# Stage steps divided at two seams, GpSimd's weight jobs in pieces, causal masks as quarter products

## The diff under test

Each mLSTM step is divided into parts (0 to 3, given as a second argument), and each engine issues in a part what it listed there. `run` puts the parts of steps 0 and 1 between window steps 9, 10 and 11, and those of steps 8 and 9 between causal steps 0 to 4; the feed-forward's steps 0 to 2 each stand one place later among causal steps 33 to 36. GpSimd's splitting of weights is done by columns in two or four pieces and the rotary tables in four, each at the end of a step of its own. In the causal stage, the mask of a half (64 columns of identity by 256) is put in by two 64x64 quarter products in place of one 128x128 product.

```diff
-def split_weights(pool, t, name, layer):
+def split_weights(pool, t, name, layer, part=0, parts=1):
...
+    n = w.shape[-1]
+    cols = slice(n * part // parts, n * (part + 1) // parts)
+    pool.tensor_copy(hi[:, cols], w[:, cols]).then_inc(t["s_split"], 1)
+    pool.wait_ge(t["s_split"], done - 2 * (parts - part - 1) - 1)
+    pool.tensor_tensor(lo[:, cols], w[:, cols], hi[:, cols].bitcast(F32), ALU.subtract).then_inc(t["s_split"], 1)
...
# mlstm, scalar
-        def step(i):
-            if live(i, 0, N):
+        def step(i, parts):
+            if 0 in parts and live(i, 0, N):
                 norm_rstd(act, nm, eps, i)
                 input_norm(i)
...
-            if live(i, 0, N):
+            if 1 in parts and live(i, 0, N):
                 turned(i)
...
# mlstm, tensor
-        def step(i):
-            if live(i, 1, N):
+        def step(i, parts):
+            if 1 in parts and live(i, 1, N):
                 decay_logs(i - 1, 0)
-            if live(i, 0, N):
+            if 1 in parts and live(i, 0, N):
                 turn(i)
...
-            if live(i, 0, N):
+            if 2 in parts and live(i, 0, N):
                 sums(i)
-            if live(i, 1, N):
+            if 3 in parts and live(i, 1, N):
                 output(i - 1)
...
# mlstm, vector
+            if 2 in parts and live(i, 0, N):
                 forget_gate(i)
                 input_gate(i)
                 log_forget(i)
...
# mlstm, gpsimd
-            if i == 2:
+            if 2 in parts and i in (1, 2):
                 pool.wait_ge(t["s_layers"], t["layers_loaded"])
-                split_weights(pool, t, "wqkv", 0)
-            if i == 4:
-                t["make_tables"](pool, 0)
-            if i == 6:
-                split_weights(pool, t, "w1", 0)
+                for part in (2 * i - 2, 2 * i - 1):
+                    split_weights(pool, t, "wqkv", 0, part, 4)
+            if 2 in parts and 3 <= i < 7:
+                t["make_tables"](pool, 0, ((i - 3) // 2,), ("sin" if i % 2 == 0 else "cos",))
+            if 2 in parts and i == 7:
+                for part in range(2):
+                    split_weights(pool, t, "w1", 0, part, 2)
...
# causal, tensor
                 for s in range(2):
-                    pe.matmul(ps_score[:, s, :], t["ident16"][:], t["causal16"][:, 0:LH // 2, :], start=True,
-                              stop=False, skip_group_check=True)
+                    for e in range(2):
+                        at, rows = e ^ s, slice(e * SEQ, (e + 1) * SEQ)
+                        pe.matmul(ps_score[at * SEQ:(at + 1) * SEQ, s, :], t["ident16"][rows, rows],
+                                  t["causal16"][rows, 0:LH // 2, :], start=True, stop=False, skip_group_check=True)
...
# feed-forward, gpsimd: from ahead of the step's own work to behind it
-            if i == 3 and layer == 0:
-                pool.wait_ge(t["s_raw"], 32)
-                split_weights(pool, t, "wqkv", 1)
-            if i == 5 and layer == 0:
-                split_weights(pool, t, "w1", 1)
-            if i == 7 and layer == 0:
-                t["make_tables"](pool, 1)
...
+            if layer == 0 and i == 3:
+                pool.wait_ge(t["s_raw"], 32)
+            if layer == 0 and 3 <= i < 7:
+                split_weights(pool, t, "wqkv", 1, i - 3, 4)
+            if layer == 0 and 4 <= i < 8:
+                t["make_tables"](pool, 1, ((i - 4) // 2,), ("sin" if i % 2 == 1 else "cos",))
+            if layer == 0 and 7 <= i < 9:
+                split_weights(pool, t, "w1", 1, i - 7, 2)
...
 def run(window, mlstm, causal, ffn):
-    for i in range(10):
+    for i in range(9):
         window(i)
-    mlstm(0)
+    mlstm(0, (0,))
+    window(9)
+    mlstm(0, (1,))
     window(10)
+    mlstm(0, (2, 3))
+    mlstm(1, (0,))
     window(11)
-    for i in range(1, 9):
-        mlstm(i)
+    mlstm(1, (1, 2, 3))
+    for i in range(2, 8):
+        mlstm(i, (0, 1, 2, 3))
+    mlstm(8, (1,))
     causal(0, 0)
-    mlstm(9)
+    mlstm(8, (2,))
     causal(0, 1)
+    mlstm(8, (3,))
+    mlstm(9, (0,))
+    causal(0, 2)
+    mlstm(9, (1,))
+    causal(0, 3)
+    mlstm(9, (2,))
     for layer in range(DEPTH):
-        for i in range(2 if layer == 0 else 3, 32):
+        for i in range(4 if layer == 0 else 3, 32):
             causal(layer, i)
-        for i in range(3):
-            causal(layer, 32 + i)
-            if i < 2:
-                ffn(layer, i)
+        causal(layer, 32)
+        causal(layer, 33)
+        ffn(layer, 0)
+        causal(layer, 34)
         causal(layer, 35)
+        ffn(layer, 1)
+        causal(layer, 36)
         ffn(layer, 2)
-        causal(layer, 36)
```

More of the change, by code:

```diff
@@ L101 @@
 XPARTS = ((0, 1), (1, 2), (2, 4), (4, 8))
-def split_weights(pool, t, name, layer):
+def split_weights(pool, t, name, layer, part=0, parts=1):
     w, hi, lo, done = t[name], t[f"{name}_hi"][layer], t[f"{name}_lo"][layer], t["split"][name, layer]
-    pool.tensor_copy(hi[:], w[:]).then_inc(t["s_split"], 1)
-    pool.wait_ge(t["s_split"], done - 1)
-    pool.tensor_tensor(lo[:], w[:], hi[:].bitcast(F32), ALU.subtract).then_inc(t["s_split"], 1)
+    n = w.shape[-1]
[3 more added lines that the diff above has]
+    pool.tensor_tensor(lo[:, cols], w[:, cols], hi[:, cols].bitcast(F32), ALU.subtract).then_inc(t["s_split"], 1)
 class Norm:
@@ L529, in mlstm @@
     N = GROUPS
+    LAST = N + 1
     NB = 3
@@ L588, in sync @@
     def sync(sp):
-        def step(i):
+        def step(i, parts):
+            if 0 not in parts or i > N:
+                return
             if i == 0:
@@ L761, in output_norm, with step @@
                                bias=yshift[:, j:j + 1], scale=ny.rstd[:, j:j + 1]).then_inc(s_y, 1)
-        def step(i):
-            if live(i, 0, N):
+        def step(i, parts):
+            if 0 in parts and live(i, 0, N):
                 norm_rstd(act, nm, eps, i)
                 input_norm(i)
-            if live(i, 2, N):
+            if (0 if i == LAST else 1) in parts and live(i, 2, N):
                 squares(i - 2)
-            if live(i, 0, N):
+            if 1 in parts and live(i, 0, N):
                 turned(i)
-            if live(i, 2, N):
+            if 1 in parts and live(i, 2, N):
                 head_rms(i - 2)
-            if live(i, 1, N):
+            if 1 in parts and live(i, 1, N):
                 decays(i - 1, 0)
@@ L776, in step @@
                 lower_bound(i - 1)
-            if live(i, 0, N):
+            if 2 in parts and live(i, 0, N):
                 forget(i)
-            if live(i, 2, N):
+            if 2 in parts and live(i, 2, N):
                 norm_rstd(act, ny, eps, i - 2)
@@ L911, in step @@
                 log_forget(i)
-            if live(i, 1, N):
+            if 2 in parts and live(i, 1, N):
                 weights(i - 1, 0)
                 weights(i - 1, 1)
-            if live(i, 0, N):
+            if 2 in parts and live(i, 0, N):
                 running_max(i)
@@ L936, in residual, with step @@
             pool.tensor_tensor(x, x, hn[:].rearrange("p (h j) d -> p j h d", j=GT), ALU.add).then_inc(s_x, 1)
-        def step(i):
-            if i == 0:
+        def step(i, parts):
+            if 0 in parts and i == 0:
                 pool.wait_ge(t["s_consts"], 16)
@@ L1240, in vector, with make_tables @@
         return step
-    def make_tables(pool, layer):
+    def make_tables(pool, layer, halves=(0, 1), kinds=("cos", "sin")):
         cos, sin = c("rot")[:, 0:2 * LHD], c("rot")[:, 2 * LHD:4 * LHD]
@@ L1250, in make_tables @@
         wait(pool, s_rsin, 2 * N * layer)
-        for n in range(2):
+        for n in halves:
             heads = slice(n * LH, (n + 1) * LH)
-            pool.tensor_tensor(costab[:, heads, :], over(part(cos, n)), over(qks[:, n, :]), ALU.mult).then_inc(s_tab, 1)
-            for lo, hi in ((0, HT), (HT, 0)):
+            if "cos" in kinds:
+                pool.tensor_tensor(costab[:, heads, :], over(part(cos, n)), over(qks[:, n, :]),
+                                   ALU.mult).then_inc(s_tab, 1)
+            for lo, hi in ((0, HT), (HT, 0)) if "sin" in kinds else ():
                 pool.tensor_tensor(sintab[:, heads, lo:lo + HT], over(part(sin, n)[:, lo:lo + HT]),
@@ L1595, in build @@
                 t[f"{name}_{part}"] = [shared(f"{name}_{part}0", [P, n], F32R)]
-        t["split"] = {("wqkv", 0): 2, ("w1", 0): 4, ("wqkv", 1): 6, ("w1", 1): 8}
+        t["split"] = {("wqkv", 0): 8, ("w1", 0): 12, ("wqkv", 1): 20, ("w1", 1): 24}
         t["s_layers"], t["s_split"], t["s_made"], t["s_consts"] = (
```

## What the kernel has to compute

```python
def reference(x, ctx, ...):
    x = x + attn(layernorm(x), ...)              # stage "window": 16 heads of 8, five places
    x = x + xattn(layernorm(x), ctx, ctx, ...)   # stage "mlstm": 4 heads of 32
    x = x + ffn(layernorm(x), ...)               # two layers, each "causal" and then "ffn"
    return x

def _layer(x, wqkv, qs, ksc, wo, lg, lb, w1, b1, w2, b2):
    q, k, v = split(shift_token(x) @ wqkv, 3)
    q, k = rotary_xpos(l2norm(q) * qs, l2norm(k) * ksc)
    sim = einsum("bhwid,bhwjd->bhwij", q * 8.0, k)
    attn = softmax(where(causal, sim, -max))
    x = x + (attn @ v) @ wo
    h = layernorm(shift_token(x)) * lg + lb
    a, g = split(h @ w1 + b1, 2)
    return x + (a * gelu(g)) @ w2 + b2
```

## The kernel as it stood

| | value |
|---|---|
| median of 3 runs | 842.68 us |
| the profiled execution | 841.58 us, span 839.5 us |
| TensorE (PE) busy | 758.9 us, 90% |
| VectorE (DVE) busy | 666.6 us, 79% |
| GpSimd (POOL) busy | 549.2 us, 65% |
| ScalarE (ACT) busy | 495.3 us, 59% |
| chain that ended last | GpSimd 34%, issue 20%, TensorE 20%, VectorE 7%, ScalarE 4% |

### Its profile

How to read it: one execution, slowest core, us unless ns; L and a number is a source line. 1 busy time by engine, 2 the same in 40 slices (tenths; PEclk the granted TensorE clock), 3 DMA queues, 4 the chain that set the end, 5 groups by cost and what they waited for, 6 DMA issues and landing times.

```text
span 839.5 us, 23857 instructions
## 1 busy us (share of the span) xinstructions
PE 758.9 (90%) x8912; PEld 585.4 (70%) x8920; DVE 666.6 (79%) x1488; ACT 495.3 (59%) x1156; POOL 549.2 (65%) x570
## 2 busy tenths in 40 slices
PE   4899759989769999999997899999999999986996
PEld 1455438778646787887885678767788878865885
DVE  2798645877559999999997498689999999973894
ACT  4665214556437777777775443477777777753441
POOL 3688631453248888888886346288888888853450
PEclk9999755555559999999999799999999999986999
DMA  9300001112000000000000000000000000000011
GB/s 290 56 1 1 0 1 27 41 37 78 6 0 2 2 3 2 2 3 3 2 3 2 2 1 1 1 2 3 2 3 3 2 2 2 3 2 1 26 38 38
DMA packets 27840, 14.59 MB, mean 17 GB/s; under 512 B 17792, under 2 KB 25088, under 8 KB 27728
## 3 DMA queue, kind: packets, MB, share of 16 engines
q1 hardware_dynamic: 27056, 12.32, 5.6%
q10 hardware_dynamic: 672, 0.76, 0.3%
HBM read 10.97 MB, written 2.10 MB: 16 GB/s over the span
## 4 chain that ended last, share of the span: by engine, by line
POOL 34%; issue 20%; PE 20%; DVE 7%; ACT 4%; POOLq 1%; DVEq 0%; ACTq 0%
POOL c_rot L1282 11%; POOL c_rsum L1292 10%; POOL c_pnorm L1273 7%; PE ps L1385 4%; PE ps L685 3%; PE ps L1360 3%; PE ps L1361 2%; PE ps L1362 2%; POOL c_ssc L1267 2%; POOL X L936 1%; DVE f_h L1464 1%; PE ps L1394 1%; DVE yn_stats L129 1%; PE ps L1118 1%; PE ps L1046 1%
## 5 line engine op out<-in xcount | busy, mean ns | idle before, releaser
L1292 POOL TENSOR_TENSOR c_rsum<-c_rcos,c_rsin 128x512 f32<-128x512 f32 x128 | 161.1, 1280 | 19.6 <-DVE c_rsin L1200 19.6
L1282 POOL TENSOR_TENSOR c_rot<-c_rsum,c_inv 128x512 f32<-128x512 f32 x128 | 130.8, 1043 | 7.4 <-ACT c_inv L1154 3.8
L1199 DVE TENSOR_TENSOR c_rcos<-ps,c_costab 128x512 f32<-128x512 f32 x128 | 87.9, 686 | 30.0 <-ACT c_sq L1129 29.5
L1020 PE MATMUL ps<-wqkv_hi,c_x_hi 128*128 128x512 f32 x192 | 88.5, 461 | 9.8 <-DVE c_x_lo L1226 9.4
L1273 POOL TENSOR_TENSOR c_pnorm<-c_prob,c_sinv 128x512 f32<-128x512 f32 x64 | 66.7, 1042 | 39.6 <-DVE c_sinv L1239 39.6
L1129 ACT ACTIVATE c_sq<-ps 128x512 f32<-128x512 f32 x128 | 75.4, 590 | 26.0 <-PE ps L1022 22.5
L1200 DVE TENSOR_TENSOR c_rsin<-ps,c_sintab 128x512 f32<-128x512 f32 x128 | 87.1, 680 | 0.0
L1135 ACT ACTIVATE c_qkT<-ps 128x512 f32<-128x512 f32 x128 | 76.1, 595 | 3.3 <-PE ps L1106 3.3
L1231 DVE TENSOR_REDUCE c_ss<-c_sq 128x16 f32<-128x1024 f32 x64 | 77.3, 1209 | 0.0
L1021 PE MATMUL ps<-wqkv_lo,c_x_hi 128*128 128x512 f32 x192 | 77.1, 402 | 0.0
L1022 PE MATMUL ps<-wqkv_hi,c_x_lo 128*128 128x512 f32 x192 | 77.1, 401 | 0.0
(11 more groups left out here) (189 smaller groups left out, 1926.1 us busy)
## 6 DMA issues: line engine op xcount, KB each, us to landing
b_ctxT<-in_ctxT SPq DMA_DIRECT2D x8, 256.0 KB, 3.2
ctxpad<-in_ctx SPq DMA_DIRECT2D x32, 64.0 KB, 2.6
out<-Y SPq DMA_DIRECT2D x8, 256.0 KB, 2.3
wqkv<-in_wqkv SPq DMA_DIRECT2D x2, 768.0 KB, 8.2
w<-in_w SPq DMA_DIRECT2D x2, 341.0 KB, 5.8
X<-in_x SPq DMA_DIRECT2D x2, 256.0 KB, 4.7
X<-in_x SPq DMA_DIRECT2D x1, 512.0 KB, 8.4
lwo<-in_lwo SPq DMA_DIRECT2D x2, 256.0 KB, 6.1
```

What stands on the lines that cost most here:

```text
L1020: pe.matmul(out, x_hi[:, g % 2, :], w_hi[:, cols], start=True, stop=False)
L1199: dve.tensor_tensor(rcos[:, heads], qk[:, heads], costab[:, heads], ALU.mult).then_inc(s_rcos, 1)
L1282: pool.tensor_tensor(rot[:, heads], rsum[:, heads], inv[:, heads].unsqueeze(2).broadcast_to([P, LH, LHD]), ALU.mult).then_inc(s_rot, 1)
L1292: pool.tensor_tensor(rsum[:, heads], rcos[:, heads], rsin[:, heads], ALU.add).then_inc(s_rsum, 1)
```

## Forecast, written ahead of the run

The prediction took TensorE to be the limit in the causal stage. From 842.7 us it took 7 (first seam), 8 (second seam), 6 (masks) and 2 (GpSimd pieces, later feed-forward): about 820 us, 806 to 834 in 8 of 10 cases.

## Measured

The edit saved 1.7% of the run time.

The changed kernel takes 828.29 us (median of 4 runs, 826.16 to 829.40) against 842.80 us before: 14.5 us less, ratio 0.9828 with a 95% interval of 0.9801 to 0.9854. The profiled execution has a span of 824.0 us (839.5 before).

A forecast was written before the change was run, and what follows sets the result against it.

The forecast's parts named there:

- about 2 us, with no row to hold it to: GpSimd's jobs in pieces and the later feed-forward steps: together about 2 us less, without a profile row behind it.
- that last term: Last item of the forecast sum: GpSimd's jobs in pieces and the later feed-forward steps, about 2 us.
- The first seam: Window stage to first mLSTM steps: dividing the step shortens the gap by some 8 us, 1 returns: minus 7 us.
- the normalisation moves ahead of window step 9: Window stage: only the first mLSTM input's turning and copy stay in the gap, about 2.8 us instead of 10.7.
- 1 us comes back: Window stage: putting the rest of the mLSTM step between window steps 10 and 11 costs 1 us.
- The second seam: mLSTM steps 8 and 9 to causal stage: causal steps 1 to 3 fill TensorE's idles, 8 of 11.7 us back.
- the clock's rising earlier: Clock at half from 100 to about 249 us; an earlier rise, not counted on, was the way below 808.
- The masks: Causal stage: if quarter products overlap across array quarters and two banks, 0.1 us goes per tile, times 64: 6 us.
- TensorE is the limit: Causal stage: TensorE sets the pace, 40.00 us busy of 40, against VectorE's 37.26.

## Afterwards

### Why the prediction was right in the sum and wrong in its terms

I forecast 820 us, between 806 and 834, and faster. It came out at 828.3 us (ratio 0.9828, 0.9801 to 0.9854), faster by 14.5 us where the sum had 23.

**The main cause of the gain: the order at the end of the causal stage.** Moving feed-forward steps 0 to 2 one place later among the last causal steps is worth 9.0 us: with that order alone put back as before, the kernel took 837.33 us against 828.29. I had put this and GpSimd's pieces together at "about 2 us, with no row to hold it to". That was the step that failed most: the two measured 9.0 and 5.5 us, and I had not read the passage in the trace. There the old order put feed-forward work ahead of the last causal tiles' on GpSimd and ScalarE. TensorE waited twice for probabilities behind it (2.54 and 2.74 us; with the new order once, 2.31 us), and the last tile's scores started 21.3 us after the last causal input, with the new order 16.3 us after it. The old order bought nothing with that: the first feed-forward product's operand lay ready for 11.5 us, because its PSUM banks wait for the last causal tile.

**The second cause: GpSimd's jobs in pieces**, the other half of that last term. With the jobs whole again the kernel took 833.82 us, so pieces, each behind its step's own work, are worth 5.5 us; size and place weren't tried apart. Four VectorE normalisations of 1.10 us in all took 5.51 us beside the whole split of a weight, and two of them ended within 0.1 us after a GpSimd instruction of it. The Trainium skill, in "GPSIMD Engine Reference", section "1. Specifications", says that GpSimd's SBUF interfaces are shared with VectorE and that some VectorE modes contend there. The trace agrees: 1.10 us beside an idle GpSimd, 5.51 us beside a busy one. It doesn't tell which mode was at work.

**The first seam: wrong sign.** I took 7 us for what is 4.5 us lost: with the first seam as before, the kernel took 823.74 us. The gap between the last turning of the window's probabilities and their high part did shrink as forecast, from 10.7 to 2.5 us. I looked only at the gap that the change empties, and not at where its work goes, and two steps failed there. That "the normalisation moves ahead of window step 9" had no price in my sum: mLSTM's normalisation waits there on ScalarE 5.12 us for VectorE, holds the window's copies behind it and leaves TensorE idle for 4.67 us, and the gap opens 7.5 us later. And "1 us comes back" from the rest of the step was 6.3 us: from the high part to the window's last rows 21.85 us pass in place of 15.52, with GpSimd waiting 7.33 us for mLSTM step 1's statistics ahead of the window's last sums.

**The second seam: right sign, mis-sized.** I forecast 8 us; between landmarks of the two traces it gave 3.1. Causal step 2's projection did come 13.2 us sooner, but the same thing happened: mLSTM's last normalisation now stands on ScalarE ahead of a causal copy, and TensorE idles 4.34 us for it. I hadn't counted on the clock's rising earlier; it did (1.00 over 230 to 235 us, 0.50 before) and fell again (0.66 over 250 to 260 us, 1.00 before), and what that was worth isn't shown. This seam wasn't undone by itself, so its share is read and not tried.

**The masks: nothing in place of 6 us.** The mechanism inside TensorE held: the four quarters overlap, and the scores follow after 0.14 us in place of 0.32. The Trainium skill's "TensorEngine Tiling (Array Packing)", section "Key Properties", says that different tiles can load and multiply in parallel, and the trace agrees by these starts. What failed is "TensorE is the limit", which I read from 40.00 us busy in 40. With whole masks put back the kernel took 828.67 us. The causal step is set by a loop of 6.54 us through VectorE's rotary products, largest score and subtraction, TensorE's attention output and projection, and ScalarE's square. One VectorE operation of about 0.2 us more in each step took the kernel to 837.88 us when put into that loop. The same operation at the end of VectorE's step left it at 826.83 us. TensorE's saved time became a wait: from the start of the rotated products' turning to the attention output 1.01 us before, 1.18 after.

The parts as single runs measured them, 9.0 for the order, 5.5 for the pieces, -4.5 for the first seam and 0.4 for the masks, with the 3.1 us read for the second seam, give 13.5 of the 14.5 us. The parts overlap a little: in layer 0's passage the old order alone costs 6.0 us, the whole job alone 2.8, and both together 6.3.

That the range held was luck, for errors of both signs cancelled: 21 us were forecast for the seams and masks, which gave about -1, and 2 us for the rest, which gave 14.5.

### What to carry to other kernels

When the steps of two pipelines are interleaved on in-order queues, don't ask what the moved piece fills, but what stands behind it on each queue while it waits, and whether its result can be used before the old stage has left the shared buffers. A piece whose consumer is blocked anyway is best put later. And an engine that is busy all the time isn't proof that it sets the step: close the loop from one step to the same event of the next by start times, and try one small operation inside and one outside of it.

### What the runs showed that I had not expected

Two operations of the same kind and size, in the same engine's step, cost about 10 us or nothing according to their place (837.88 and 826.83 us, 828.29 without them).

In the changed kernel four short VectorE operations on 128x128 (1.10 us together) took 2.1 us beside small GpSimd work, and with the whole job back 5.51 us beside it, so the price of a GpSimd job is partly paid on VectorE.

The passage from causal to feed-forward also ran at another clock. In the kernel with the old order TensorE was granted 0.59 of full speed from 460 to 470 us, and 0.98 in the changed kernel, whose first feed-forward product falls in that stretch. Over the whole passage, from the last causal input to the first feed-forward residual of layer 0, it was 0.82 and 0.92. How much of the 9.0 us is due to that wasn't tried.
